# Stacked keys and queries in another row layout: 32 rows a part, three key and three query transfers a batch

## The chip, the cores and the metric

The kernel runs on one core of one Trainium2 chip. The metric is the device time of one execution in microseconds (us). Names of engines: PE is TensorE (PEld its weight load), DVE VectorE, ACT ScalarE, POOL GpSimd, SP SyncE, which here issues every DMA of the first stage.

## What is computed

The reference is one transformer block over 16 sequences of 112 tokens of width 256. First a cross attention with 16 heads of width 16 against a context of 375 tokens, then a mixture-of-experts attention with 8 heads and 8 experts, which the change doesn't touch. Cut to the part that matters:

```python
q = _split_heads(layernorm(x) @ Wq.T + bq)      # 16 heads x 112 x 16
k = _split_heads(ctx @ Wk.T + bk)               # 16 heads x 375 x 16
v = _split_heads(ctx @ Wv.T + bv)
scores = einsum('bhqd,bhkd->bhqk', q, k)
scores = scores * tau[b] + delta[b, k]
p_attn = softmax(scores / sqrt(16))
x = x + (p_attn @ v, heads joined) @ Wo.T + bo
x = x + mixture_of_experts_attention(layernorm(x))
```

## The kernel before, in words

There are three blocks one after the other: `cross_block` (the cross attention, to about 441 us), `attend_block` and `output_block`. Only the first is changed. It works on one batch (sequence) after another, 16 in all, in a software pipeline: step b does the last part of batch b-1 and b-2, the softmax part of batch b, the row maxima of batch b+1 and the projections of batch b+2, and loads for b+3. The steps run from -2 to 17. Each engine has its own hand-written list of a step's work, told by u = 0 to 11 (scores_t and softmax of a batch come in 12 pieces), and semaphores tie the lists together.

Products are made in three single-pass matmuls of a high part (rounded to fp32r) and a low part: high x low, low x high, high x high. For the scores these three are one matmul: high and low parts of the keys are stacked in rows of the contraction, in `kst` (kh, kl, kh), those of the queries in `qst` (qh, qh, ql), with two more rows that add delta, and for the transposed scores rows that subtract the row maximum. Eight pairs of heads (HALF = 8) share a stack; one head of a pair is in the first half, the other in the second. There are three slots of `kst` and `qst`, used in turn.

Before, the first half's rows stand at 0 to 49 and the second's from 64 on (`r = 64 * half + DK * j`, DK = 16), the queries of the other half's rows are zero, and memsets at the start put the zeros there (`clear` on POOL for slots 1 and 2, DVE for slot 0). `stack_k` (L186, L188) sends each half in three transfers of 16 rows, each 188 KB, and a transfer of delta rows; `stack_q` (L204) sends six transfers of 56 KB. `maxima` (L210) sends the negated row maxima of half n of the eight (mx0 or mx1) in two transfers. One step thus issues eight, six and four such transfers.

Who makes and who needs these things, with the lines of the profile:

- POOL: `c_low` (L277), the low part of the context; `q_low` (L287); `v_split` (L300 to L304) for the second block; `inverse_root` (L281, L308).
- ACT: `softmax` (L400), `k_high` (L363), `q_high` (L369), `max_high` (L375), `c_high` (L351), and copies out of PSUM (L381 and others).
- DVE: `maximum` (L524), the row maxima of the scores; `k_low` (L457); `q_scaled` (L474); `attended` (L495, L497); `max_low` (L464), which releases `maxima` on SP; `norm` (L453), `x2_norm` (L515), `values` (L485).
- PE: `scores` (L655), which waits at g = 0 for all the stacks of its batch; `scores_t` (L682), which waits at u = 0 for mx0 and at u = 6 for mx1; `k_project`, `v_project` (L591); `output_project` (L724); transposes (L597, L671, L707); `weighted` (L698).

SP's step is: load_values(b+1), load_ctx(b+3), load_x(b+3), store_x2(b-2), stack_k(b+2, 0), maxima(b, 1), stack_k(b+2, 1), stack_q(b+2), at b = 14 the four loads of `qk_full` for the second block (L243), store_x1(b-1), maxima(b+1, 0), load_residual(b). All are on one queue.

Of the kernel before, what the change touches and what calls it, by code (L numbers as in the profile page):

```python
# [16 lines left out]
F32 = mybir.dt.float32  # L17
# [16 lines left out]
UN = 4 * NC  # L34
RING = 8
S_AT = (1, 2, 4, 5, 7, 8, 10, 11)
# [8 lines left out]
ROW_D = 3 * DK  # L45
ROW_M = 64 + ROW_D + 2
ROWS_S = ROW_M
# [41 lines left out]
def cross_block(nc, t, dr):  # L89
# [5 lines left out]
    with ExitStack() as ctx:  # L95
# [9 lines left out]
        for n in plain:  # L105
# [7 lines left out]
        keep_hi = sb("keep_hi", [4 * QUAD, 1])  # L113
        cst = sb("cst", [128, KD, SKP])
# [5 lines left out]
        qf = sb("qf", [128, KD, S])  # L120
        qh = sb("qh", [128, KD, S], F32R); ql = sb("ql", [128, KD, S], F32R)
# [4 lines left out]
        nm = sb("nm", [S, 2, 2, QUAD]); nmd = sb("nmd", [S, 2, 2, 2, QUAD])  # L126
        mr = sb("mr", [4 * QUAD, S], F32R)
        mx = [sb(f"mx{n}", [4 * QUAD, S], F32R) for n in range(2)]
# [11 lines left out]
            "wk_in", "wq_in", "wv_in", "wo_in", "small_in", "w_hi", "w_lo", "d_q", "d_hi", "d_lo", "d_out", "tau", "consts", "keep", "zeros0", "zeros1", "zeros2", "v_ones", "fixed", "blank",  # L140
            "vst_in", "v_hi", "v_lo",
# [11 lines left out]
        def has(b):  # L153
            return 0 <= b < B

        @block.sync
        def _(sp):
# [16 lines left out]
            def stack_k(b, half):  # L174

                sp.wait_ge(s["k_lo"], 2 * b + half + 1)
                if b >= 3:
                    sp.wait_ge(s["st_sc"], UN * (b - 2))
                else:
                    sp.wait_ge(s[f"zeros{b}"], 2)  # L180
                    if half == 0:
                        fixed_rows(b)
                slot = kst[b % 3]
                for j, part in enumerate((kh, kl, kh)):
                    r = 64 * half + DK * j
                    sp.dma_start(slot[r:r + DK].bitcast(F32), part[:, half].bitcast(F32)).then_inc(s[f"k_in{half}"], 16)  # L186
                r = 64 * half + ROW_D
                sp.dma_start(slot[r:r + 2].bitcast(F32), spread(dscr[0:2, b, :], 1, HALF)).then_inc(s[f"k_in{half}"], 16)  # L188

            def fixed_rows(b):  # L190

                sp.dma_start(kst[b][ROW_M:ROW_M + 4].bitcast(F32), spread(dscr[2:6, 0, :], 1, HALF)).then_inc(s["fixed"], 16)
                for half in range(2):
                    r = 64 * half + ROW_D
                    sp.dma_start(qst[b][r:r + 2, :, S * half:S * half + S].bitcast(F32), spread(dscr[2:4, 0, 0:S], 1, HALF)).then_inc(s["fixed"], 16)

            def stack_q(b):
                sp.wait_ge(s["q_hi"], b + 1)
                sp.wait_ge(s["q_lo"], b + 1)
                slot = qst[b % 3]  # L200
                for half in range(2):
                    for j, part in enumerate((qh, qh, ql)):
                        r = 64 * half + DK * j
                        sp.dma_start(slot[r:r + DK, :, S * half:S * half + S].bitcast(F32), part[:, half].bitcast(F32)).then_inc(s["q_in"], 16)  # L204

            def maxima(b, n):
                sp.wait_ge(s["m_lo"], 2 * b + n + 1)
                for half in range(2):
# [16 lines left out]
            def step(b):  # L225
                if has(b + 1):
                    load_values(b + 1)
                if has(b + 3):
                    load_ctx(b + 3)
                    load_x(b + 3)  # L230
                if has(b - 2):
                    store_x2(b - 2)
# [1226 lines left out]
```

## Time and profile before

| | |
|---|---|
| timed runs, three | 1362.5, 1358.0, 1362.0 us; median 1362.04 us |
| the profiled execution | 1359.2 us, its span 1357.3 us |
| busy share of the span | PE 86%, PEld 72%, DVE 69%, ACT 35%, POOL 14% |
| mean granted TensorE clock | 0.941 of full speed |
| DMA | 147 MB in 148161 packets, mean 108 GB/s |
| first block | about 0 to 441 us, 16 batches |

The span is the time from the first to the last instruction of one profiled execution. Idle time of an engine costs something only where the next thing on the path waits for it; what released a waiting instruction stands behind an arrow in the rows. In rows in order of time the columns are start in us, duration in us, engine, line, operation, output and inputs, shape, count, and in brackets the idle time ahead and what ended it. In rows of stretches they are the stretch, its length, then busy us (and instructions) of PE, PEld, DVE, ACT and POOL, then the granted TensorE clock (1.00 is 2.4 GHz, 0.50 is 1.2 GHz), the mean busy share of the 16 DMA engines, and GB/s.

### The profile page before, as it was taken

The numbers are of one execution on the slowest core, as the hardware profiler recorded it, in microseconds if no ns is written. First come the engines' busy times: TensorE is split into PE (matmuls) and PEld (weight loads), VectorE is DVE, ScalarE is ACT, GpSimd is POOL, SyncE is SP. The second block draws the span as 40 slices with busy tenths as digits, with TensorE's granted clock in tenths as the row PEclk, the third lists the DMA queues.
The fourth block names the chain that finished last, engine by engine and source line by source line (L and its number), as shares of the span: only waits on it lengthen the run. The fifth ranks groups of instructions, "written<-read, shape, count | busy, mean of one in ns | idle before, by whom it ended". The sixth has DMA issues, their size and how long they took to land. (4 is left out here: it accounts for less than half of the span.)

```text
span 1357.3 us, 24150 instructions
## 1 busy us (share of the span) xinstructions
PE 1170.1 (86%) x7888; PEld 982.7 (72%) x7888; DVE 937.8 (69%) x2148; ACT 471.1 (35%) x1139; POOL 195.5 (14%) x178
## 2 busy tenths in 40 slices
PE   3577777887776699999999999999937999999998
PEld 2466666676654678787878787878726788888887
DVE  5646666666753766666666666666649988898897
ACT  2234344343433323232323232323224344344343
POOL 4212322223221320000000000000035200000000
PEclk9778999888988899999999999999969999999999
DMA  6655666666551310101010101010248466756753
GB/s 128 116 94 123 118 106 134 116 131 114 116 111 53 125 38 10 49 21 37 20 37 21 37 22 36 22 36 22 92 169 286 166 226 227 232 193 224 222 188 116
DMA packets 148161, 147.12 MB, mean 108 GB/s; under 512 B 48364, under 2 KB 143232, under 8 KB 147072
## 3 DMA queue, kind: packets, MB, share of 16 engines
q1 hardware_dynamic: 148096, 146.27, 41.5%
q8 instruction: 38, 0.62, 0.2%
q14 instruction: 27, 0.22, 0.1%
HBM read 106.37 MB, written 15.65 MB: 90 GB/s over the span
## 5 line engine op out<-in xcount | busy, mean ns | idle before, releaser
L1357 PE MATMUL ps<-c_ow,c_wh 128*128 (+1 forms) x896 | 322.0, 403 | 35.8 <-DVE c_wl L1306 35.8
L1054 DVE SCALAR_TENSOR_TENSOR b_vacc<-ps,b_gate,b_vacc 112x128 f32<-112x128 f32 x896 | 246.4, 344 | 129.9 <-ACT b_vacc L955 82.2
L1358 PE MATMUL ps<-c_ow,c_wl 128*128 (+1 forms) x896 | 253.8, 283 | 0.0
L1357 PEld LDWEIGHTS ps<-c_ow,c_wh 128*128 128x128 f32 x896 | 171.4, 191 | 80.6 <-issue 37.9
L1135 PE MATMUL ps<-v_hi,b_x2v 128*112 128x512 f32 x640 | 210.9, 398 | 0.0
L524 DVE TENSOR_REDUCE a_nm<-ps 112x2 f32<-112x750 f32 x128 | 119.8, 936 | 131.3 <-PE ps L655 129.6
L1288 ACT CAST c_wh<-ps 128x512 fp32r<-128x512 f32 x224 | 130.9, 587 | 196.3 <-DVE ps L1312 163.1
L1312 DVE TENSOR_TENSOR ps<-c_cx,c_gb 128x512 f32<-128x512 f32 x224 | 171.0, 786 | 17.3 <-DMA c_gb<-gscr 17.1
L400 ACT ACTIVATE a_pf<-ps 125x448 f32<-125x448 f32 x192 | 101.8, 539 | 213.4 <-PE ps L682 213.0
L1358 PEld LDWEIGHTS ps<-c_ow,c_wl 128*128 128x128 f32 x896 | 172.4, 192 | 0.0
L1306 DVE TENSOR_TENSOR c_wl<-ps,c_wh 128x512 fp32r<-128x512 f32 x224 | 153.6, 688 | 24.0 <-ACT c_wh L1288 15.5
L1135 PEld LDWEIGHTS ps<-v_hi,b_x2v 128*112 128x112 f32 x640 | 112.2, 175 | 35.2
L1135 PE MATMUL ps<-v_lo,b_x2v 128*112 128x512 f32 x320 | 127.0, 397 | 0.0
L1135 PE MATMUL ps<-b_late_hi,b_x2v 128*112 128x512 f32 x384 | 124.9, 393 | 0.0
L682 PE MATMUL ps<-a_qst,a_kst 128*125 128x224 f32 x384 | 86.5, 317 | 43.1 <-DMA a_qst<-a_mx 42.9
L955 ACT ACTIVATE b_vacc<-ps,b_gate 112x128 f32<-112x128 f32 x128 | 48.0, 376 | 190.8 <-PE ps L1135 190.8
L682 PEld LDWEIGHTS ps<-a_qst,a_kst 128*125 128x125 f32 x384 | 64.9, 203 | 56.6 <-issue 49.0
L655 PE MATMUL ps<-a_kst,a_qst 114*112 114x376 f32 x256 | 71.6, 362 | 36.4 <-DVE a_nm L524 34.3
L900 POOL TENSOR_TENSOR b_att<-b_att,b_rden 112x896 f32<-112x896 f32 x16 | 26.9, 1683 | 465.6 <-DVE b_rden L1036 465.6
L1115 PE MATMUL ps<-b_x2a,b_qk_hi 128*128 128x224 f32 x512 | 87.6, 276 | 0.0
L1135 PEld LDWEIGHTS ps<-b_late_hi,b_x2v 128*112 128x112 f32 x384 | 67.0, 174 | 22.0
L1115 PEld LDWEIGHTS ps<-b_x2a,b_qk_hi 128*128 128x128 f32 x512 | 79.0, 195 | 0.0
(154 smaller groups left out, 1736.1 us busy)
## 6 DMA issues: line engine op xcount, KB each, us to landing
c_gb<-gscr SPq DMA_DIRECT2D x56, 1024.0 KB, 5.0
a_kst<-a_kh SPq DMA_DIRECT2D x64, 188.0 KB
cscr<-b_cs SPq DMA_DIRECT2D x32, 224.0 KB, 2.5
c_stage<-in_ow SPq DMA_DIRECT2D x7, 1024.0 KB, 9.2
c_cx<-cscr SPq DMA_DIRECT2D x7, 1024.0 KB, 5.7
a_cst<-in_ctxT SPq DMA_DIRECT2D x16, 376.0 KB, 4.2
a_kst<-a_kl SPq DMA_DIRECT2D x32, 188.0 KB
v_lo_full<-in_vw SPq DMA_DIRECT2D x16, 320.0 KB, 3.6
```

Of the source, the lines that this page charges most:

```text
L400: a.activation(pf[n % RING][:], PS[0:KC, 2 + n % 2, 0:4 * S], ACT.Exp).then_inc(s["p"], 1)
L524: v.tensor_reduce(nm[:, n, :, g % QUAD], PS[0:S, 0:2, 0:SK], AX.X, ALU.max, negate=True).then_inc(s["mx"], 1)
L655: m = mm(PS[0:S, half, 0:SKP], qst[b % 3][0:ROWS_S, g, S * half:S * half + S], kst[b % 3][0:ROWS_S, g], start=True, stop=True)
L682: m = mm(PS[0:KC, 2 + n % 2, j * 2 * S:(j + 1) * 2 * S], kst[b % 3][:, i, KC * c:KC * c + KC], qst[b % 3][:, i], start=True, stop=True)
L1054: ins = v.scalar_tensor_tensor(out=vacc[:, h], in0=PS[0:S, u % 4, k * P:(k + 1) * P], scalar=gate[:, G * odd + h, e:e + 1], in1=vacc[:, h] ...
L1115: m = mm(PS[:, 5 - i % 2, 2 * j * S:2 * (j + 1) * S], l[:, k, c], x2a[:, r, k], start=(n == 0), stop=(n == 5))
L1135: m = mm(PS[0:S, u % 4], x2v[:, l, k], expert_columns(r, k, h, half * 512), start=(n == 0), stop=(n == 5))
L1288: a.copy(wh[q][:], w[q]).then_inc(s["w_hi"], 1)
L1306: v.tensor_tensor(wl[q][:], w[q], wh[q][:].bitcast(F32), ALU.subtract).then_inc(s["w_lo"], 1)
L1312: v.tensor_tensor(w[q], spread(cx[slot][:, h], 1, 2), gb[odd][:, 2 * q:2 * q + 2], ALU.mult).then_inc(s["w"], 1)
L1357: mm(PS[:, 4 + 2 * slot + i], wh[q][:, e, r], ow[:, he], start=(first and e == 0), stop=False, skip_group_check=True)
L1358: m = mm(PS[:, 4 + 2 * slot + i, 0:D], wl[q][:, e, r], ow[:, he, 0], start=False, stop=False, skip_group_check=True)
```

## The change

Within `cross_block`:

- The stacks have rows of both halves together: each part has 32 rows (ROWS_P = 2 * DK), parts at 0, 32 and 64, delta rows at 96 and 97 and the rows of the maxima at 98 and 99. A contraction takes 98 rows in `scores` and 100 in `scores_t`, instead of 114 and 128. The order of the weights' columns (`woven`) is changed to suit.
- `stack_k` sends both halves at once: three transfers of 376 KB and one of delta rows, when k_low of both halves is done. `stack_q` sends three transfers, of rows twice as long. `maxima` sends one transfer.
- The zeros that keep the halves apart now come with the queries: `q_scaled` writes 2 * S columns a row, multiplied by a `tau_half` that is tau/4 in the partitions of one half and 0 in the others. `qf`, `qh`, `ql` are twice as wide. The memsets of the stacks and their semaphores are gone.
- The order on SP: maxima(b, 1) stands ahead of stack_k, load_values(b+1) at the end of the step, the loads of `qk_full` after that. On the other engines the order within a step is as before, now written as a plain list.
- The prologue: x is loaded first, biases bv and bo later under a semaphore of their own; DVE does stats(0) and norm(0) at once; ACT rounds wk and wv before delta; POOL takes inverse_root(0) ahead of c_low(0), and inverse_root(1) ahead of c_low(1).

The diff, cut to its core:

```diff
-ROW_D = 3 * DK
-ROW_M = 64 + ROW_D + 2
-ROWS_S = ROW_M
+ROWS_P = 2 * DK
+ROW_D = 3 * ROWS_P
+ROW_M = ROW_D + 2
+ROWS_T = ROW_M + 2
...
-            def stack_k(b, half):
-
-                sp.wait_ge(s["k_lo"], 2 * b + half + 1)
+            def stack_k(b):
+
+                sp.wait_ge(s["k_lo"], 2 * b + 2)
...
                 for j, part in enumerate((kh, kl, kh)):
-                    r = 64 * half + DK * j
-                    sp.dma_start(slot[r:r + DK].bitcast(F32), part[:, half].bitcast(F32)).then_inc(s[f"k_in{half}"], 16)
-                r = 64 * half + ROW_D
-                sp.dma_start(slot[r:r + 2].bitcast(F32), spread(dscr[0:2, b, :], 1, HALF)).then_inc(s[f"k_in{half}"], 16)
+                    r = ROWS_P * j
+                    sp.dma_start(slot[r:r + ROWS_P].bitcast(F32), part[:].bitcast(F32)).then_inc(s["k_in"], 16)
+                sp.dma_start(slot[ROW_D:ROW_D + 2].bitcast(F32), spread(dscr[0:2, b, :], 1, HALF)).then_inc(s["k_in"], 16)
...
             def stack_q(b):
                 sp.wait_ge(s["q_hi"], b + 1)
                 sp.wait_ge(s["q_lo"], b + 1)
-                slot = qst[b % 3]
-                for half in range(2):
-                    for j, part in enumerate((qh, qh, ql)):
-                        r = 64 * half + DK * j
-                        sp.dma_start(slot[r:r + DK, :, S * half:S * half + S].bitcast(F32), part[:, half].bitcast(F32)).then_inc(s["q_in"], 16)
+                if b >= 3:
+                    sp.wait_ge(s["st_sc"], UN * (b - 2))
+                for j, part in enumerate((qh, qh, ql)):
+                    r = ROWS_P * j
+                    sp.dma_start(qst[b % 3][r:r + ROWS_P].bitcast(F32), part[:].bitcast(F32)).then_inc(s["q_in"], 16)
 
             def maxima(b, n):
                 sp.wait_ge(s["m_lo"], 2 * b + n + 1)
-                for half in range(2):
-                    r = ROW_M + 2 * half
-                    sp.dma_start(qst[b % 3][r:r + 2, QUAD * n:QUAD * n + QUAD, S * half:S * half + S].bitcast(F32),
-                                 mx[n][2 * QUAD * half:2 * QUAD * half + 2 * QUAD, :].bitcast(F32)).then_inc(s[f"m_in{n}"], 16)
+                sp.dma_start(qst[b % 3][ROW_M:ROW_M + 2, QUAD * n:QUAD * n + QUAD].bitcast(F32), mx[n][:].bitcast(F32)).then_inc(s[f"m_in{n}"], 16)
...
             def step(b):
...
+                on(b + 3, load_ctx)
+                on(b + 3, load_x)
+                on(b - 2, store_x2)
+                on(b, maxima, 1)
+                on(b + 2, stack_k)
+                on(b + 2, stack_q)
+                on(b - 1, store_x1)
+                on(b + 1, maxima, 0)
+                on(b, load_residual)
+                on(b + 1, load_values)
                 if b == B - 2:
...
             g.memset(half_pow[:], -0.5).then_inc(s["consts"], 1)
             g.memset(vf[0][:], 1.0).then_inc(s["v_ones"], 1)
-            pool.wait_ge(s["consts"], 1)
-            c_low(0)
-            inverse_root(0)
-            clear(1)
-            q_low(0)
...
+            pool.wait_ge(s["consts"], 1)
+            inverse_root(0)
+            c_low(0)
...
                 for m in range(KD):
-                    v.tensor_scalar(qf[:, m], PS[:, 4, m * S:(m + 1) * S], bq[:, m:m + 1], tau4[:, b:b + 1],
-                                    ALU.add, ALU.mult).then_inc(s["qf"], 1)
+                    v.scalar_tensor_tensor(out=qf[:, m].rearrange("p (h s) -> p h s", h=2), in0=spread(PS[:, 4, m * S:(m + 1) * S], 1, 2),
+                                           scalar=bq[:, m:m + 1], in1=spread(tau_half[:, b], 2, S), op0=ALU.add, op1=ALU.mult).then_inc(s["qf"], 1)
...
+            v.memset(tau_half[:], 0.0).then_inc(s["tau"], 1)
             v.memset(PS[:, 5], 0.0).then_inc(s["blank"], 1)
-            v.memset(kst[0][:].bitcast(F32), 0.0).then_inc(s["zeros0"], 1)
-            v.memset(qst[0][:].bitcast(F32), 0.0).then_inc(s["zeros0"], 1)
...
+            stats(0)
+            norm(0)
+            weights_low(0)
```

## Rows read from the trace of the kernel before

**Rows 1.** Busy times by stretch, two steady steps of the first block.
```profile
202.00:226.50 24.50, 19.40 (x192) 16.95 (x191) 15.52 (x33) 9.59 (x22) 6.56 (x8) 0.88 0.64 118
226.50:250.10 23.60, 18.50 (x192) 15.96 (x191) 15.69 (x33) 9.60 (x22) 6.55 (x8) 0.93 0.67 122
```

**Rows 2.** TensorE in order of time, one step, and the end of a late step.
```profile
226.22 0.41 PE L597 MATMUL ps<-ident,a_x 112*128 112x112 f32 x2 [0.63 <-DVE a_x L515]
226.48 0.45 PE L682 MATMUL ps<-a_qst,a_kst 128*125 128x224 f32 x2
...
236.00 0.38 PE L597 MATMUL ps<-ident,a_af 112*128 112x112 f32 x2 [0.35 <-DVE a_mx L464]
238.47 0.64 PE L682 MATMUL ps<-a_qst,a_kst 128*125 128x224 f32 x2 [2.09 <-DMA a_qst<-a_mx]
238.91 0.44 PE L591 MATMUL ps<-a_wv_hi,a_cl 128*125 128x256 f32 x1
...
241.49 1.28 PE L724 MATMUL ps<-a_wo,a_at 128*112 128x256 f32 x4
...
245.21 0.36 PE L591 MATMUL ps<-a_wv_hi,a_cl 128*125 128x256 f32 x1
...
246.00 0.60 PE L682 MATMUL ps<-a_qst,a_kst 128*125 128x224 f32 x4
...
392.88 0.67 PE L682 MATMUL ps<-a_qst,a_kst 128*125 128x224 f32 x4 [0.66 <-DMA a_qst<-a_mx]
```

**Rows 3.** SyncE's issues in order of time.
```profile
223.89 1.35 SPq L210 DMA_DIRECT2D a_qst<-a_mx  x2
...
235.88 1.36 SPq L210 DMA_DIRECT2D a_qst<-a_mx  x2
237.34 0.60 SPq L186 DMA_DIRECT2D a_kst<-a_kh  x1
```

**Rows 4.** VectorE, GpSimd and ScalarE in order of time, the same step.
```profile
224.24 1.78 POOL L277 TENSOR_TENSOR a_cl<-a_cst,a_ch 128x752 fp32r<-128x752 f32 x1 [1.15 <-ACT a_ch L351]
224.86 1.31 DVE L515 TENSOR_SCALAR a_x<-a_xb,a_mv,a_rstd 112x256 f32<-112x256 f32 x1
226.09 0.40 DVE L453 TENSOR_SCALAR a_xn<-a_xin,a_mv,a_rstd 112x256 f32<-112x256 f32 x1
...
230.88 0.53 ACT L381 COPY a_od<-ps 128x448 f32<-128x448 f32 x1
...
234.59 0.66 POOL L287 TENSOR_TENSOR a_ql<-a_qf,a_qh 128x224 fp32r<-128x224 f32 x1 [8.57 <-ACT a_qh L369]
...
235.55 0.31 DVE L464 SCALAR_TENSOR_TENSOR a_mx<-a_mr,a_keep_hi,ps 16x112 fp32r<-16x112 f32 x1
```

**Rows 5.** Stretches of one us: loads, stacked keys twice, end of the stacked queries.
```profile
229.00:230.00 1.00, 1.00 (x45) 0.82 (x33) 1.00 (x2) 0.46 (x2) 0.00 (x0) 1.00 1.03 396
...
233.00:234.00 1.00, 1.00 (x11) 0.98 (x8) 0.00 (x0) 0.29 (x1) 0.00 (x0) 1.00 1.13 131
...
241.00:242.00 1.00, 1.00 (x6) 0.88 (x5) 0.00 (x0) 0.00 (x0) 0.00 (x0) 0.51 1.03 107
...
244.00:245.00 1.00, 1.00 (x30) 0.82 (x20) 1.00 (x3) 0.00 (x0) 0.00 (x0) 1.00 1.22 148
```

**Rows 6.** The prologue and step 0 in order of time.
```profile
12.86 0.68 PE L591 MATMUL ps<-a_ch,a_wk_lo 128*128 128x376 f32 x1 [12.86 <-DVE a_wk_lo L574]
...
13.77 2.60 POOL L311 MEMSET a_kst<- 128x3008 f32 x1
...
13.96 4.08 DVE L453 TENSOR_SCALAR a_xn<-a_xin,a_mv,a_rstd 112x256 f32<-112x256 f32 x1 [0.56 <-POOL a_rstd L281]
...
35.15 0.94 PE L655 MATMUL ps<-a_kst,a_qst 114*112 114x376 f32 x2 [2.08 <-DMA a_qst<-a_ql]
...
63.13 1.37 SPq L210 DMA_DIRECT2D a_qst<-a_mx  x2
...
69.54 0.73 PE L682 MATMUL ps<-a_qst,a_kst 128*125 128x224 f32 x2 [6.00 <-DMA a_qst<-a_mx]
```

More of the change, by code:

```diff
@@ L154, in has, with on @@
             return 0 <= b < B
+        def on(b, work, *args):
+            if has(b):
+                work(b, *args)
         @block.sync
@@ new lines, in maxima_twice @@
+            def maxima_twice(b, n):
+                if b:
+                    dve.wait_ge(s["mT"], 2 * (b - 1) + n + 1)
+                dve.wait_ge(s["mx"], 8 * b + 4 * n + 4)
+                v.tensor_copy(nmd[:, n], spread(nm[:, n], 1, 2)).then_inc(s["mxd"], 1)
+            def step(b):
+                on(b - 2, x2_low)
+                on(b + 1, maximum, 0)
+                on(b + 2, k_low, 0)
+                on(b + 1, maximum, 1)
+                on(b + 2, q_scaled)
+                on(b + 1, maximum, 2)
+                on(b - 1, attended)
+                on(b, max_low, 1)
+                on(b + 2, k_low, 1)
+                on(b + 1, maximum, 3)
+                on(b + 1, maxima_twice, 0)
+                on(b + 3, stats)
+                on(b + 1, maximum, 4)
+                on(b + 2, values, 0)
+                on(b - 1, residual_sum)
+                on(b + 1, maximum, 5)
+                on(b + 2, values, 1)
+                on(b + 1, max_low, 0)
+                on(b + 1, maximum, 6)
+                on(b - 1, x2_norm)
+                on(b + 3, norm)
+                on(b + 1, maximum, 7)
+                on(b + 1, maxima_twice, 1)
@@ L713, in attention_transpose @@
                     pe.wait_ge(s["m_lo"], 2 * (b + 1) + 2)
-                else:
+                elif has(b + 3):
+                    pe.wait_ge(s["qf"], 2 * (b + 3) + 2)
+                elif has(b - 1):
                     pe.wait_ge(s["x2_lo"], b)
@@ new lines, in step @@
+                on(b, scores_t, 0)
+                on(b + 2, k_project, 0)
+                on(b, scores_t, 1)
+                on(b + 1, scores, 0)
+                on(b + 2, x_transpose)
+                on(b - 1, weighted, 1)
+                on(b, scores_t, 2)
+                on(b + 1, scores, 1)
+                on(b + 2, q_project)
+                on(b, scores_t, 3)
+                on(b + 2, k_project, 1)
+                on(b - 1, weighted_transpose)
+                on(b, max_transpose, 1)
@@ new lines, in step @@
+                on(b, scores_t, 4)
+                on(b + 1, scores, 2)
+                on(b, scores_t, 5)
+                on(b + 1, scores, 3)
+                on(b - 1, attention_transpose)
+                on(b, scores_t, 6)
+                on(b + 2, v_project, 0)
+                on(b + 2, v_project, 1)
+                on(b - 1, output_project)
+                on(b, scores_t, 7)
+                on(b + 1, scores, 4)
+                on(b, weighted, 0)
+                on(b, scores_t, 8)
@@ L770, in _ @@
+                on(b + 1, scores, 5)
+                on(b + 1, max_transpose, 0)
+                on(b + 2, v_project, 2)
+                on(b, scores_t, 9)
+                on(b, scores_t, 10)
+                on(b + 1, scores, 6)
+                on(b, scores_t, 11)
+                on(b + 1, scores, 7)
+                on(b - 1, x2_transpose)
             for b in range(-2, B + 2):
```

299 lines of the change are left out of this document (104 added, 195 removed), and 1 row of the table s.

## The prediction, made before the change was run

> **What bounds the kernel now.** I read the busy times by stretch first, one stretch for each step of the first stage [rows 1]. A steady step takes 23.6 us, and 24.5 us where the granted clock is lower; no engine is full (PE 18.5 of 23.6 us, DVE 15.7, ACT 9.6, POOL 6.6), and the DMA share is 0.67. So a chain of waits bounds it, and the next view is TensorE in order of time [rows 2]. It has two holes a step. The large one is 2.09 us, ahead of scores_t of u=6 at 238.47: PE waits for the maxima of the second half (mx1) to land in the stacked queries. The small one is 0.63 us at 226.22: x2_transpose waits for DVE's x2_norm. SyncE's issues [rows 3] and the other engines [rows 4] give the causes. max_low ends at 235.86, two transfers of mx1 are issued from 235.88 in 1.36 us, and PE goes on at 238.47: 2.59 us after the first issue began, 1.23 us after both were out. And x2_norm takes 1.31 us from 224.86, where the same shape takes 0.40 us at 226.09; it ends at 226.17, 0.15 us after POOL's c_low (224.24 + 1.78 = 226.02). The maxima of the first half (mx0), issued at 223.89, would land at the same distance of 2.59 us, 226.48, just as the transposes of 226.22 end. Two things tie there.
>
> Last, the DMA by microsecond [rows 5]. Loads from HBM into 128 partitions move 396 GB/s; the stacked keys, which go from SBUF into 16 partitions, 107 to 131 GB/s; the end of the stacked queries, in packets of 448 B, 148 GB/s; all at a DMA share near 1.
>
> **The change, part by part.** The sum is made against the profiled execution: 1359.2 us with a span of 1357.3 us; the median of the timed runs, 1362.0, lies 2.8 us above it, within their spread of 4.5 us.
>
> (a) One maxima transfer for two. A pair of issues takes 1.36 us [rows 3], so one takes 0.68 us, and the wait at u=6 shortens by as much. The one transfer carries 16 packets of 448 B instead of 8 (bounds 0 and 0.3 us: nothing, as the latency dominates, or a quarter of the 1.23 us from issue to use); I take 0.1, nearer to nothing since a packet is a small part of any transfer in rows 5. That leaves 0.6 us x 16 batches = **-9.6 us** (-6 to -11). Nothing else is late there: the attention transposes end at 236.38 [rows 2], and v_project waits for a k_low that SP's next issue at 237.34 already has.
>
> (b) The same for mx0 hides behind x2_norm as long as c_low runs. In the last two batches there is none, PE waits for mx0 (0.66 us in the first of them [rows 2]) and the gain shows: **-1 us**.
>
> (c) SP's order. maxima(b,1) now stands ahead of all of stack_k, not between its halves. In a steady step the first half's keys are long through and mx1 pays nothing for them. In step 0 it pays: issued at 63.13, used at 69.54, 6.41 us instead of 2.59 [rows 6], with that half's keys just ahead in the queue. **-3.8 us** (-4 to 0).
>
> (d) The keys in one burst. Behind mx1 each step now sends keys (1155 KB), delta rows (48 KB) and queries (688 KB instead of 344, as each row now fills both halves' columns): 1.89 MB, where half the keys used to go ahead in a quiet stretch. Seven issues of some 0.6 us replace fourteen, so SP isn't the limit, and stack_k's new wait for both k_low costs it nothing, as mx1's own issue ends later. Behind the burst stand x1's store and mx0, and scores_t of u=0 waits for mx0. The first packet moves at about 237.8. What decides is the rate. At 127 GB/s, near the upper end of today's keys, the burst takes 14.9 us; at the loads' 396 GB/s 4.8 us. Small packets aren't the limit (448 B moves no slower than 1504 B), nor are the engines (they move 396 elsewhere); what differs between these rows is how many partitions are written, and that goes from 16 to 32. So I take twice today's rate, 250 GB/s: 7.6 us, drained at 245.4. mx0 is issued at about 246.8, so the burst costs **0 us**. That holds down to 184 GB/s (drained at 248.1, which lets mx0 land by 249.4, when x2_norm lets go). The Trainium skill bears on this: by "SBUF — State Buffer", Door 1: The DMA port swizzle, the port follows from bits 2 to 4 and 6 of the partition number, so that 16 adjacent rows reach 4 of 16 ports and 32 rows 8, with 109 and 218 GB/s as limits and 104 and 189 GB/s measured for 1 MiB. The trace's 107 to 131 GB/s agrees with the first; by the page's lowest figure the burst would be an estimated 10 us, drained at 247.8, and the term still 0.
>
> (e) Wider element work. q_scaled, q_high and q_low handle 448 columns instead of 224. q_low, 0.66 us, becomes some 1.1 us on POOL, since c_low on 752 columns takes 1.78 us; POOL is busy through that stretch already without DVE's chain slowing. q_high becomes 0.53 us, as the 128x448 copy on ACT [rows 4]; max_high behind it ends well before DVE, which is at attended, takes it up. q_scaled falls into DVE's wait for the next scores. Uncovered these would be 0.2 us each on the path to mx1. Stacks of 98 and 100 rows instead of 114 and 128 leave every column count, so PE's times stay. **0 us** (0 to +3).
>
> (f) The prologue. Gone are the memsets of the stacks, on DVE and on POOL (2.60 us for one of POOL's four), and a wait for two of the small loads. norm(0) took 4.08 us from 13.96 [rows 6] because a memset of POOL began at 13.77 and another followed; k_low stood behind it. "SBUF — State Buffer" of the Trainium skill, Who interferes with whom, says that the pair of ports that VectorE and GpSimd share goes to the one that starts first for its whole instruction; the row agrees. Now x is loaded first, norm(0) ends near 9.9 and the low part of wk near 10.5, so PE starts at 10.5 instead of 12.86. k_high waits for the delta rows in DRAM until about 14.4; from there the second k_low ends some 3.7 us earlier than now, near 20.7. The stacks follow: first packet at 22.8, 7.6 us by the rate of (d), 2 us to land, 32.4 instead of 35.15 when PE now starts scores. **-2.5 us** (-5 at 396 GB/s, +5 at 127).
>
> (g) The four loads of qk_full go out near 413, at the end of step 14, instead of right behind its mx1: 2.4 MB with load_values ahead, some 6 us at 396 GB/s, with mx1 of the last batch behind: **+1 us** (0 to 2). load_values itself, one place later, still lands 5 us ahead of v_split.
>
> Sum: -9.6 - 1 - 3.8 - 2.5 + 1 = -15.9. 1359.2 - 15.9 = 1343.3; with a little of the median's distance, 1344.
>
> **The rivals.** *The stacked transfers keep their rate (slower).* Then mx0 queues behind the burst: from mx1's issue 1.9 us to the first packet, 14.9 us of traffic, 1.1 us to land, 9.4 us from there to the next mx1 (226.48 to 235.88): 27.3 us a step against a mean of 24.0. In the 13 steps with stacks that is +43 us; with +4.6 in the prologue, -3.8 of (c), +1 of (g) and -2 of the last batches 1359.2 becomes 1402. It decides below 184 GB/s. For it: every transfer into few partitions moves at this rate here, and step 0 shows that maxima do queue behind keys. Against it: the argument of (d). Chance 0.16. *A rate in between*: at 160 GB/s the drain comes 1.5 us past the point, +20 us over 13 steps, 1363. 0.11.
>
> *The clock stays up.* After the large hole PE runs at 1.2 GHz: v_project's twelve matmuls take 2.58 us (238.91 to 241.49), where six take 0.79 us at 2.4 GHz (245.21 to 246.00) [rows 2]. Twelve would take 1.6, and with the output projection some 1.5 us a step are lost. If a hole of 1.4 us no longer brings the clock down, 16 x 1.5 = 24 us more are gained: 1320. Against it: the holes just before this one stay. 0.13.
>
> *The second issue isn't what PE waits for.* If the 2.59 us are one transfer's latency and the other ran beside it, (a) and (b) give nothing: 1354. 0.10.
>
> **How the numbers follow.** Forecast 1344: 0.50; slow rival 0.16; rates between 0.11; clock 0.13; no gain from (a) 0.10. The likeliest case's own range, from its bounds, is 1334 to 1352. The range 1320 to 1372 takes in the clock's case and rates down to some 150 GB/s, and leaves the slow rival out. A measurement tells about 0.3%, 4 us, from no change. Faster: 0.50 + 0.13 + 0.10 = 0.73; the rates between fall 0.07 on the same and 0.04 on slower, with the slow rival 0.20.
>
> **What would show it.** Right: the hole ahead of scores_t of u=6 at 1.4 to 1.5 us; stacked keys above 200 GB/s, the DMA quiet when mx0 is issued; the first matmul near 10.5, the first scores near 32.4; in step 0 mx1 used 2 us after its issue. Wrong: a wait of some 3 us for mx0 at u=0 in every step with the DMA busy up to it, or an unchanged 2.1 us at u=6.

## The result: 7.3% slower, and the profile after

The changed kernel takes 1460.18 us (median of 4 runs, 1456.96 to 1464.82) where the kernel before takes 1361.99 (1357.99 to 1362.50): a ratio of 1.0726, interval 1.0702 to 1.0750. The forecast was 1344, the range 1320 to 1372. The profiled execution took 1458.44 us with a span of 1456.5, against 1359.2 and 1357.3 before.

First the busy times by stretch, as in [rows 1]: two neighbouring steps of the changed kernel, then the thirteen steady steps of the first stage together, from the scores_t of u=0 at 93.74 to that at 485.32.

```profile
213.80:243.30 29.50, 19.21 (x190) 16.34 (x191) 14.95 (x32) 9.90 (x22) 7.02 (x8) 0.85 0.64 108
243.30:273.00 29.70, 22.61 (x190) 19.21 (x190) 14.95 (x32) 9.90 (x22) 7.02 (x8) 0.73 0.65 108
...
93.74:485.32 391.58, 279.84 (x2471) 237.76 (x2471) 192.57 (x411) 127.87 (x285) 88.90 (x102) 0.76 0.63 103
```

The same thirteen steps of the kernel before:

```profile
81.02:392.88 311.86, 245.52 (x2471) 211.73 (x2471) 202.80 (x411) 123.78 (x285) 82.86 (x102) 0.91 0.64 118
```

A step takes a mean of 30.1 us instead of 24.0. Over the thirteen steps the same 2471 matmuls keep PE busy 34.3 us longer (279.84 against 245.52), at a granted clock of 0.76 instead of 0.91, and PE idles 45.4 us more (111.74 against 66.34). So two things grew together: waiting, and slow matmuls behind the waits. TensorE in order of time, for [rows 2]:

```profile
227.31 0.45 PE L663 MATMUL ps<-a_qst,a_kst 100*125 100x224 f32 x2 [1.52 <-DMA a_qst<-a_mx]
...
227.84 0.28 PE L565 MATMUL ps<-a_wv_hi,a_ch 128*125 128x256 f32 x1
...
237.15 0.41 PE L571 MATMUL ps<-ident,a_x 112*128 112x112 f32 x2 [0.64 <-DVE a_x L489]
243.31 0.73 PE L663 MATMUL ps<-a_qst,a_kst 100*125 100x224 f32 x2 [5.74 <-DMA a_qst<-a_mx]
...
244.18 0.52 PE L565 MATMUL ps<-a_cl,a_wk_hi 128*128 128x376 f32 x1
...
258.42 0.41 PE L565 MATMUL ps<-a_wv_hi,a_ch 128*125 128x256 f32 x1
...
485.32 1.15 PE L663 MATMUL ps<-a_qst,a_kst 100*125 100x224 f32 x4 [4.38 <-DMA a_qst<-a_mx]
```

The hole ahead of scores_t of u=6, 2.09 us before, is 1.52: the change did there what it was meant to. But the transposes at 237.15 are followed by a hole that was not there at all: 5.74 us in which PE waits for mx0. It stands in each of the thirteen steps, from 2.96 to 5.81 us, 53.4 us together. Behind it k_project's matmul takes 0.52 us, where the granted clock is 0.50 (243.31 to 248.00), which is 1.2 GHz. Behind the hole of 1.52 us v_project's matmuls take 0.28 us in this step and 0.41 in the next (258.42). SyncE's issues, for [rows 3]:

```profile
225.29 0.66 SPq L208 DMA_DIRECT2D a_qst<-a_mx  x1
226.06 0.58 SPq L189 DMA_DIRECT2D a_kst<-a_kh  x1
...
234.82 0.65 SPq L208 DMA_DIRECT2D a_qst<-a_mx  x1
```

mx1 is issued at 225.29 and used at 227.31: 2.02 us (2.59 before). mx0 is issued at 234.82 and used at 243.31: 8.5 us. Between the two issues and their uses lies the burst of keys and queries. The DMA by stretch, for [rows 5]: the whole burst, two stretches of keys, and the microsecond behind the burst.

```profile
226.90:242.10 15.20, 8.40 (x93) 6.84 (x93) 8.52 (x21) 4.46 (x10) 4.40 (x5) 0.90 1.01 130
228.00:229.00 1.00, 1.00 (x11) 1.00 (x10) 0.00 (x0) 0.58 (x2) 0.98 (x2) 1.00 1.02 111
229.00:230.00 1.00, 1.00 (x8) 0.85 (x6) 0.00 (x0) 0.00 (x0) 0.00 (x0) 1.00 1.14 129
...
242.00:243.00 1.00, 0.00 (x0) 0.00 (x0) 0.00 (x0) 0.00 (x0) 0.00 (x0) 0.50 0.10 32
```

1.89 MB forecast, 130 GB/s over 15.2 us measured, the DMA full throughout and quiet (0.10) just before PE goes on. The keys, now written to 32 rows, move at 111 and 129 GB/s; written to 16 rows they moved at 107 and 131 [rows 5]. Twice as many rows brought nothing. The prologue, for [rows 6], in TensorE's order:

```profile
8.83 0.68 PE L565 MATMUL ps<-a_ch,a_wk_lo 128*128 128x376 f32 x1 [8.83 <-DVE a_wk_lo L534]
...
19.80 0.55 PE L565 MATMUL ps<-a_wv_hi,a_cl 128*125 128x256 f32 x1 [1.40 <-DVE a_kl L431]
...
38.55 0.94 PE L630 MATMUL ps<-a_kst,a_qst 98*112 98x376 f32 x2 [8.37 <-issue]
...
64.95 0.76 PE L663 MATMUL ps<-a_qst,a_kst 100*125 100x224 f32 x2 [11.32 <-DMA a_qst<-a_mx]
```

Everything up to the stacks is earlier than forecast (first matmul 8.83, second k_low just before 19.80), the first scores are later than before (38.55 against 35.15), and mx0 of the first batch, issued at 52.08 behind a whole burst, is used at 64.95.

**Where the 99.2 us of span went**: 12.7 before the scores_t of u=0 at 93.74 (81.02 before), 79.7 from there to that of 485.32 (391.6 us against 311.9), 6.8 behind it.

### The profile page after: what moved, and what is told of

It is laid out like the page before. It is cut to its first block and busy times, and to the rows that moved or that the text cites. A ratio compares the mean times of both kernels' runs of the same rounds, so it can differ in the third digit from the quotient of the medians.

```text
span 1456.5 us, 23966 instructions
## 1 busy us (share of the span) xinstructions
PE 1209.5 (83%) x7888; PEld 1014.0 (70%) x7888; DVE 919.7 (63%) x2148; ACT 476.3 (33%) x1139; POOL 194.1 (13%) x174
## 5 line engine op out<-in xcount | busy, mean ns | idle before, releaser
L1297 DVE TENSOR_TENSOR ps<-c_cx,c_gb 128x512 f32<-128x512 f32 x224 | 171.1, 787 | 17.9 <-DMA c_gb<-gscr 17.8
L663 PE MATMUL ps<-a_qst,a_kst 100*125 100x224 f32 x384 | 96.4, 347 | 100.1 <-DMA a_qst<-a_mx 99.7
L663 PEld LDWEIGHTS ps<-a_qst,a_kst 100*125 100x125 f32 x384 | 73.2, 226 | 118.2 <-issue 102.2
L630 PE MATMUL ps<-a_kst,a_qst 98*112 98x376 f32 x256 | 77.5, 387 | 42.6 <-DVE a_nm L498 34.2
```

What stands on the lines that cost most here:

```text
L630: m = mm(PS[0:S, half, 0:SKP], qst[b % 3][0:ROW_M, g, S * half:S * half + S], kst[b % 3][0:ROW_M, g], start=True, stop=True)
L663: m = mm(PS[0:KC, 2 + n % 2, j * 2 * S:(j + 1) * 2 * S], kst[b % 3][0:ROWS_T, i, KC * c:KC * c + KC], qst[b % 3][0:ROWS_T, i], start=True, ...
L1297: v.tensor_tensor(w[q], spread(cx[slot][:, h], 1, 2), gb[odd][:, 2 * q:2 * q + 2], ALU.mult).then_inc(s["w"], 1)
```

## The experiments

**Theory:** the fold, a transfer that writes the data of 128 partitions into fewer rows, several partitions to a row, keeps its rate whatever the number of rows, so the burst holds the engines until mx0's data are late. **Rivals:** the rate did rise and something else is late (SyncE's queue, the packets' size, the HBM side); or what costs is PE's clock and not the wait.

### 1. The rate of the copies by itself

This kernel holds nothing but copies. Each case is three transfers of 385 KB (1155 KB, a batch's keys), timed by a mark of DVE before and after. The cases as (out, in), comments added; N is 3:

```python
[(hb[j], src[:]) for j in range(N)],                              # to HBM
[(k16[16 * j:16 * j + 16], src[:]) for j in range(N)],            # 128 partitions -> 16 rows
[(k32[32 * j:32 * j + 32], src[:]) for j in range(N)],            # -> 32 rows
[(k64[j][:], src[:]) for j in range(N)],                          # -> 64 rows
[(wide[j][:], src[:]) for j in range(N)],                         # -> 128
[(wide[j][:], k32[32 * j:32 * j + 32]) for j in range(N)],        # 32 rows -> 128
[(k32[32 * j:32 * j + 32], hb[j]) for j in range(N)],             # HBM -> 32
[(k16[16 * j:16 * j + 16], hb[j]) for j in range(N)],             # HBM -> 16
[(wide[j][:], hb[j]) for j in range(N)],                          # HBM -> 128
[(k32[32 * j:32 * j + 32], k32[96:128]) for j in range(N)],       # 32 rows -> 32
[(k32[32 * (j % 3):32 * (j % 3) + 32], src[:]) for j in range(N)],  # third case, middle one issued by ScalarE
```

> Only copies: each case is three transfers of 385 KB issued back to back, with nothing else running, and VectorE marks the start and the end of each case. In order: SBUF to HBM; SBUF (128 partitions) into 16 rows, into 32 rows, into 64 rows, into 128 rows; SBUF 32 rows into 128 rows; HBM into 32 rows, into 16 rows, into 128 rows; SBUF 32 rows into 32 rows; and SBUF into 32 rows again with the middle transfer issued by ScalarE. The rest of the computation is left out. If the number of rows written sets the rate (the prediction's argument), 32 rows go at about twice the rate of 16 (some 125 and 250 GB/s), and HBM into 32 rows is as slow as SBUF into 32. If it is the copy from SBUF to SBUF itself, all of these go at 110 to 135 GB/s, also into 128 rows, 1155 KB take about 9.5 us plus 2 us, and HBM into 16 or 32 rows is faster than that.

DVE in order of time; the bracket is the time of the case that ends there, in the order above:

```profile
15.65 0.06 DVE L74 MEMSET mark<- 128x1 f32 x1 [4.47 <-DMA scr<-src]
27.93 0.06 DVE L74 MEMSET mark<- 128x1 f32 x1 [12.22 <-DMA k<-src]
39.55 0.06 DVE L74 MEMSET mark<- 128x1 f32 x1 [11.56 <-DMA k<-src]
51.10 0.06 DVE L74 MEMSET mark<- 128x1 f32 x1 [11.50 <-DMA k<-src]
55.80 0.06 DVE L74 MEMSET mark<- 128x1 f32 x1 [4.63 <-DMA wide<-src]
63.73 0.06 DVE L74 MEMSET mark<- 128x1 f32 x1 [7.88 <-DMA wide<-k]
71.08 0.06 DVE L74 MEMSET mark<- 128x1 f32 x1 [7.28 <-DMA k<-scr]
82.95 0.06 DVE L74 MEMSET mark<- 128x1 f32 x1 [11.82 <-DMA k<-scr]
88.42 0.06 DVE L74 MEMSET mark<- 128x1 f32 x1 [5.41 <-DMA wide<-scr]
95.92 0.06 DVE L74 MEMSET mark<- 128x1 f32 x1 [7.44 <-DMA k<-k]
107.57 0.06 DVE L78 MEMSET mark<- 128x1 f32 x1 [11.58 <-DMA k<-src]
```

From HBM the step from 16 to 32 rows is worth what the prediction hoped (11.82 to 7.28 us). From 128 partitions of SBUF it is worth 0.66 us (12.22 to 11.56), and 64 rows no more. Since 128 to 128 takes 4.63 and 32 to 32 takes 7.44, neither the source nor the number of rows is slow by itself; their combination is. By "SBUF — State Buffer" of the Trainium skill, Door 1: The DMA port swizzle, the rate follows from the ports that the rows reach; the HBM cases agree (11.82, 7.28), the fold onto 32 and 64 rows does not (11.56, 11.50), and the measurement decides.

### 2. Which property of the fold

Again nothing but copies, eight cases:

1. 128 partitions into 32 adjacent rows, three transfers
2. the same in twelve transfers, each of 32 adjacent partitions
3. the same in twelve transfers, each of every fourth partition
4. 128 partitions into 32 rows that lie four partitions apart, `(rows[j][0:128:4], src[:])`
5. from HBM in packets of 3008 B into 32 rows
6. six transfers, each of 64 adjacent partitions
7. as the kernel before: six transfers into 16 rows each
8. the queries, 688 KB

> Only copies again, each case 1155 KB (the last 688 KB) with nothing beside it, marked by VectorE. In order: (1) SBUF 128 partitions into 32 rows in three transfers, as before 11.5 us; (2) the same bytes in twelve transfers, each from 32 adjacent partitions into the same 32 rows; (3) twelve transfers, each from every fourth partition, which is the layout of the changed kernel; (4) 128 partitions into 32 rows that lie four partitions apart; (5) HBM, rows padded so that packets stay 3008 B, into 32 rows; (6) six transfers of 64 partitions into 32 rows; (7) the six transfers of 188 KB of the kernel before; (8) the query transfers of the changed kernel. If the pairing of source partitions with rows within one transfer is what keeps the rate down (many source partitions going to neighbouring rows at the same moment), (2) and (3) take 7.5 to 9 us and (4) 5 to 8, and (5) 7.3. If it is the packet of 3008 B, (2), (3) and (5) take 11.5 as (1). If SBUF as a source is what is slow, (5) alone is fast. (7) takes 11 to 12.5 in any case, (8) 6 to 7.

```profile
20.21 0.06 DVE L61 MEMSET mark<- 128x1 f32 x1 [11.69 <-DMA k<-src]
29.45 0.06 DVE L61 MEMSET mark<- 128x1 f32 x1 [9.18 <-DMA k<-src]
38.93 0.06 DVE L61 MEMSET mark<- 128x1 f32 x1 [9.42 <-DMA k<-src]
43.71 0.06 DVE L61 MEMSET mark<- 128x1 f32 x1 [4.72 <-DMA rows<-src]
51.77 0.06 DVE L61 MEMSET mark<- 128x1 f32 x1 [8.00 <-DMA k<-in_scr]
...
73.86 0.06 DVE L61 MEMSET mark<- 128x1 f32 x1 [11.74 <-DMA k<-src]
81.24 0.06 DVE L63 MEMSET mark<- 128x1 f32 x1 [7.32 <-DMA qd<-qsrc]
```

The same bytes from the same 128 partitions in packets of the same size to 32 rows take 11.69 us onto adjacent rows and 4.72 onto rows four apart: where the rows lie decides (the three transfers of case 4 go to the same 32 partitions in three tensors, those of case 1 to three groups of 32). It isn't the packets, as packets of the same size from HBM take 8.00 us into 32 adjacent rows (case 5). The old pattern takes 11.74 and the new one 11.69, so the new layout sends its keys as fast as the old, no faster. Twelve smaller transfers gain (9.18 in case 2, 9.42 in case 3), near what twelve issues of 0.6 us and the landing take anyway. Keys and queries together, 11.69 + 7.32, are 19.0 us with two latencies, in line with the 15.2 us of the burst. Why the fold onto neighbours is slow (how a transfer is dealt out to the 16 engines) no run here shows.

### 3. Undo the one burst, in the new layout

Keys again in two halves, now split by the index m within a row, so that each half still fills 32 rows; the first goes ahead of mx1, as before.

```diff
-                    sp.dma_start(slot[r:r + ROWS_P].bitcast(F32), part[:].bitcast(F32)).then_inc(s["k_in"], 16)
...
+                    sp.dma_start(slot[r:r + ROWS_P].rearrange("p (i m) s -> p i m s", m=2)[:, :, m].bitcast(F32), part[:, m].bitcast(F32)).then_inc(s[f"k_in{m}"], 16)
...
+                on(b + 2, stack_k, 0)
                 on(b, maxima, 1)
-                on(b + 2, stack_k)
+                on(b + 2, stack_k, 1)
```

> The changed kernel, with the keys sent in two halves again (heads of even and of odd index, 32 rows each), the first as soon as its k_low is done and ahead of mx1. Behind mx1 1.27 MB are then left instead of 1.89. Queue theory at 121 GB/s: 10.5 us instead of 15.6, drained about 12.3 us after mx1's issue, just when mx0 is issued and needed: its wait falls from 4 us to under 1 us a step and the time to 1350 to 1370. If the time were lost elsewhere (wider element work, the clock), the kernel stays above 1420.

Measured 1378.75 us, ratio 1.0132 (1.0106 to 1.0158), clock 0.916. TensorE around mx0:

```profile
217.00 0.73 PE L666 MATMUL ps<-a_qst,a_kst 100*125 100x224 f32 x2 [1.50 <-DMA a_qst<-a_mx]
...
229.38 0.64 PE L573 MATMUL ps<-ident,a_x 112*128 112x112 f32 x2 [0.65 <-DVE a_x L491]
...
230.58 0.52 PE L567 MATMUL ps<-a_cl,a_wk_hi 128*128 128x376 f32 x1
```

The last of these in the kernel before, at the same place of the step:

```profile
226.94 0.33 PE L591 MATMUL ps<-a_cl,a_wk_hi 128*128 128x376 f32 x1
```

mx0's hole is gone, the 1.50 us at u=6 stay. So 81 of the 98 us are the place of half the keys; 17 us remain. k_project's matmul takes 0.52 us, where the kernel before takes 0.33: the granted clock is 0.50 there (230 to 232) against 1.00 (226.5 to 228), 1.2 GHz against 2.4.

### 4. The one burst alone, in the old layout

```diff
-                if has(b + 2):
-                    stack_k(b + 2, 0)
                 if has(b):
                     maxima(b, 1)
                 if has(b + 2):
+                    stack_k(b + 2, 0)
                     stack_k(b + 2, 1)
                     stack_q(b + 2)
```

> The kernel before, with one edit: SyncE sends mx1 ahead of both halves of the keys, so that all 1.55 MB of the stacks go in one burst behind it, in the old transfers of 16 rows. Queue theory at 125 GB/s: 12.4 us, drained about 14.5 us after mx1's issue where mx0 is needed at 14.2: 1 to 2 us of new wait a step, but mx1 of step 0 lands 3.8 us earlier: 1370 to 1390. If only the longer transfers or the doubled query bytes did the harm, it stays within 1355 to 1365.

One run: 1418.72, +57 us on 1361.78, clock 0.917. mx0's holes appear here too, 1.15 to 2.9 us. That was more than expected; the order of the queue alone does more than half of the damage. The other 41 us come with the wider queries, 688 KB instead of 344 in the same burst, and the rest of the change; no run parts these.

### 5. SyncE's queue, or the engines behind it

The maxima are issued by ScalarE, whose queue holds nothing else. The first two cuts below are from SyncE's step, which keeps its waits; the others are from ScalarE's.

```diff
-                on(b, maxima, 1)
+                on(b, maxima_ready, 1)
...
-                on(b + 1, maxima, 0)
+                on(b + 1, maxima_ready, 0)
...
                 on(b, softmax, 5)
+                on(b, maxima, 1)
...
                 on(b + 3, c_high)
+                on(b + 1, maxima, 0)
```

> The changed kernel, with both maxima transfers issued by ScalarE instead of SyncE, so that they stand in another queue; SyncE keeps its waits and all other transfers. If mx0 is late because it stands behind the burst in its queue, it now lands 2 to 4 us after its issue; the stacks still land late, so the scores of the next batch wait for the queries instead (about 2 to 4 us later than they want), and the step gets 1 to 3 us shorter: 1420 to 1450. If all queues share the engines packet by packet in such a way that a later transfer waits anyway, mx0 is as late as now and the time stays at 1460.

One run: 1455.23. ScalarE in order of time, then TensorE:

```profile
236.85 0.62 ACTq L374 DMA_DIRECT2D a_qst<-a_mx  x1
```

```profile
242.58 0.73 PE L668 MATMUL ps<-a_qst,a_kst 100*125 100x224 f32 x2 [2.75 <-DMA a_qst<-a_mx]
```

Issued by another engine, mx0 still takes 5.7 us from issue to use. The DMA share is 0.96 in the microsecond from 240 and 0.17 in that from 241, so the burst ends near 241.2, and mx0 is used 1.4 us later. This step has the shortest of the thirteen holes for mx0; they are 2.75 to 6.78 us and 55.9 us together, where they were 53.4. It is not the order of SyncE's issues that holds it back but the DMA that the burst fills.

### 6. Fewer bytes, and more transfers

The first run leaves out the third part of the keys from batch 3 on, and with it that part's product.

```diff
-                for j, part in enumerate((kh, kl, kh)):
+                for j, part in enumerate((kh, kl, kh) if b < 3 else (kh, kl)):
```

> The changed kernel with the third copy of the keys (the high part against the queries' low part) sent for the first three batches only; later batches use stale rows, so that product is left out of the computation. The burst behind mx1 falls from 1.89 to 1.51 MB, 3.1 us less at 122 GB/s. If mx0 waits for the end of the burst, its wait falls from a mean of 4.1 us by that to about 1 us in each of the 13 steps, and with less time at the lower clock the kernel comes to 1400 to 1420. If the wait has another cause it stays at 1460.

One run: 1413.47; holes of 0.9 to 3.4 us, none in some steps. 385 KB less, some 3 us of burst, return 47 us over thirteen steps, 3.6 a step: nearly one for one, as a queue would have it. The second run keeps all bytes and sends each part in four transfers, by case 3 of the second set of copies:

```diff
-                    sp.dma_start(slot[r:r + ROWS_P].bitcast(F32), part[:].bitcast(F32)).then_inc(s["k_in"], 16)
+                    for i in range(QUAD):
+                        sp.dma_start(slot[r:r + ROWS_P, 2 * i:2 * i + 2].bitcast(F32), part[i:128:QUAD].bitcast(F32)).then_inc(s["k_in"], 16)
```

> The changed kernel, with each part of the keys sent in four transfers of every fourth partition instead of one transfer of 128: the same bytes into the same rows, twelve issues (7.2 us) for three. By the copies alone, twelve such take 9.4 us where three take 11.7, both with their 2 us of latency; here the queries' 7.3 - 2 us come behind. If the slow copy is what keeps the burst long, it is drained 2 us earlier, mx0's wait falls by 2 us, and the time to 1420 to 1440. If the number of issues is what counts, SyncE is busy until 11 us after mx1's issue and the queries land later: 1460 or more.

1432.30, ratio 1.0529 (1.0493 to 1.0566): 28 us back with the same bytes into the same rows, though SyncE now issues sixteen times instead of seven. mx0's holes are 1.25 to 5.35 us, 38.8 us together instead of 53.4.

### 7. The last 17 us: the order of the loads

Experiment 3 with load_values and the loads of qk_full back in their old places of SyncE's step:

```diff
+                on(b + 1, load_values)
                 on(b + 3, load_ctx)
...
+                if b == B - 2:                    # the four loads of qk_full
                 on(b - 1, store_x1)
                 on(b + 1, maxima, 0)
                 on(b, load_residual)
-                on(b + 1, load_values)
-                if b == B - 2:                    # the four loads of qk_full
```

> The changed kernel with the keys in two halves and, besides, SyncE's order of the kernel before throughout: load_values at the start of a step and the loads of qk_full ahead of x1's store. Only the layout, the single maxima transfer, the wider queries and the prologue are left of the change. Queue theory: mx1 of the last batch no longer stands behind 2.4 MB of loads (its wait falls from 4.3 to 1.5 us), 1374 to 1377 instead of 1378.8. If the wider queries or the clock cost what is left over the kernel before, it doesn't come below 1362.

1378.47, ratio 1.0122 (1.0086 to 1.0158): nothing. In the last batch mx1's hole fell from 4.26 to 1.44 us, as it should, and another place gave it back: in step 0, where mx1 stands behind half the keys in both versions, its hole grew from 1.59 to 4.71 us. So the order of the loads isn't the 17 us either. Ten steady steps of this run, and ten of the kernel before, each from one x2_transpose to that of ten steps on:

```profile
102.81:358.75 255.94, 210.67 (x1901) 182.21 (x1901) 149.44 (x321) 98.34 (x220) 70.08 (x80) 0.80 0.69 125
```

```profile
105.96:345.39 239.43, 188.42 (x1901) 162.85 (x1901) 157.25 (x321) 95.60 (x220) 65.53 (x80) 0.91 0.65 120
```

The same 1901 matmuls keep PE busy 22.3 us longer, at a granted clock of 0.80 instead of 0.91, and PE idles 5.7 us less (45.27 against 51.01), as one transfer of the maxima saves 0.57 us a step. So the new layout waits less and is slower all the same: what is left over the kernel before is slow matmuls.

### 8. Work in the hole

Here v_project(0) and (1) stand ahead of scores_t of u=6, in the hole, instead of behind it; once on experiment 7, once on the kernel before.

```diff
-                on(b, scores_t, 6)
                 on(b + 2, v_project, 0)
                 on(b + 2, v_project, 1)
+                on(b, scores_t, 6)
```

> The kernel of the run before (halves, order back), with v_project of two thirds of the values ahead of scores_t of u=6 on TensorE instead of behind it, so that its twelve matmuls fill the hole in which TensorE waits for mx1. If the clock's fall after that hole is what eats the gains, the hole is gone, v_project runs at 2.4 GHz, and a step is 2 to 3 us shorter: 1330 to 1345. If only the waiting time counts: 1.4 us x 16 less, 1350.

> The kernel before with the same one edit on TensorE (v_project ahead of scores_t of u=6). Same theory: a hole of 2.1 us filled by 1.4 us of work at the full clock: 1325 to 1340; if the clock plays no part, 1340 to 1345. It should be within 10 us of the run on the new layout, since the layout as such costs nothing.

1347.79 (ratio 0.9911, 0.9874 to 0.9949; clock 0.945) and 1347.11 (ratio 0.9893, 0.9864 to 0.9921; clock 0.954). The first is 31 us faster than without the move, the second 15 us faster than the kernel before. Both are slower than expected, and the times alone do not tell the clock from the waiting; the traces do: in the first, v_project's matmuls take 0.28 us in every steady step. With the hole filled the two layouts are equal within what the measurement can tell: the new one in this order neither costs nor gains, and the 17 us go with the clock. In the new layout PE now waits for mx0 in most steps, 0.3 to 0.95 us behind x2_transpose, which it does not in the steady steps of the other.

### 9. More work, less time

A moved matmul fills a hole and keeps the clock; to part the two, this one moves nothing. Experiment 7, with twelve further matmuls of v_project in the hole, whose results are computed again behind it:

```diff
+                on(b + 2, v_project, 0, False)
+                on(b + 2, v_project, 1, False)
                 on(b, scores_t, 6)
                 on(b + 2, v_project, 0)
                 on(b + 2, v_project, 1)
```

> The kernel with keys in halves and the order back (1378.5), with twelve more matmuls on TensorE: v_project of two thirds of the values is done once ahead of scores_t of u=6 and again behind it, where the result is counted. Nothing is taken off the path. If only waits and work count, the time is 1378 or some us more. If the fall of the clock after the hole is the cost, the second v_project runs in 1.4 us instead of 2.6 and the output projection too, 1.5 us x 14 less: about 1355 to 1362.

1345.24, ratio 0.9869 (0.9840 to 0.9899), clock 0.949. First TensorE in experiment 7, without the extra matmuls:

```profile
216.31 0.38 PE L573 MATMUL ps<-ident,a_af 112*128 112x112 f32 x2 [0.35 <-DVE a_mx L440]
218.21 0.45 PE L666 MATMUL ps<-a_qst,a_kst 100*125 100x224 f32 x2 [1.51 <-DMA a_qst<-a_mx]
...
220.70 0.42 PE L567 MATMUL ps<-a_wv_hi,a_ch 128*125 128x256 f32 x1
220.91 1.61 PE L710 MATMUL ps<-a_wo,a_at 128*112 128x256 f32 x4
```

Then with them:

```profile
227.12 0.38 PE L573 MATMUL ps<-ident,a_af 112*128 112x112 f32 x2 [0.34 <-DVE a_mx L440]
...
229.06 0.40 PE L666 MATMUL ps<-a_qst,a_kst 100*125 100x224 f32 x2
...
230.61 0.28 PE L567 MATMUL ps<-a_wv_hi,a_ch 128*125 128x256 f32 x1
230.72 1.03 PE L710 MATMUL ps<-a_wo,a_at 128*112 128x256 f32 x4
```

From the attention transposes to the output projection 3.60 us instead of 4.60, and the output projection 1.03 instead of 1.61, though twelve matmuls were added and none taken away. What PE waits for at u=6 comes no earlier (it starts 1.94 us behind the transposes' start instead of 1.90), so the 33 us, more than the 16 to 23 that were expected, are the clock. By "TensorE: Matmul & The Clock Gate" of the Trainium skill, Loop structure matters more than you think, it is the order of the loop that decides whether the matmuls stay at the full clock. Experiments 7 and 8, which differ in that order alone, agree: v_project's matmuls take 0.42 us behind the hole and 0.28 in it. Here the order is the same and the hole is filled, with the same result, 0.28 us.

### 10. The next wait

On top, x2_norm stands ahead of the 7th maximum, so that it is done before c_low starts on POOL; the next batch's norm goes behind the 8th.

```diff
-                on(b + 1, maximum, 6)
                 on(b - 1, x2_norm)
-                on(b + 3, norm)
+                on(b + 1, maximum, 6)
                 on(b + 1, maximum, 7)
+                on(b + 3, norm)
```

> The kernel of the run before (halves, order back, filler matmuls), with DVE doing x2_norm ahead of the seventh maximum and the next norm behind the eighth, so that x2_norm runs before GpSimd's c_low starts. If x2_norm behind c_low is what hides the gain of mx0's single transfer at u=0, the 0.63 us hole there closes and 0.5 us a step is saved in 13 steps: 1338 to 1340. If something else is late at u=0, or the later maximum costs as much, it stays at 1345.

1342.84, ratio 0.9855 (0.9826 to 0.9883): the fastest version here, faster than both kernels, though its 2.4 us on experiment 9 are within what the measurement can tell. TensorE:

```profile
214.02 0.35 PE L573 MATMUL ps<-ident,a_x 112*128 112x112 f32 x2
215.06 0.45 PE L666 MATMUL ps<-a_qst,a_kst 100*125 100x224 f32 x2 [0.69 <-DMA a_qst<-a_mx]
```

The hole of 0.65 us ahead of the transposes is gone and one of 0.69 us for mx0 stands behind them: the tie that the prediction read in the trace of before.

## Why the prediction was wrong

**(d) failed, and it is what made the sign wrong.** Its step was: small packets aren't the limit, nor are the engines; what differs between the rows is how many partitions are written, so 32 rows move twice as fast as 16, 250 GB/s. Measured: 111 to 129 GB/s for the keys, 130 over the burst. Rows 5 compare loads from HBM into 128 partitions with a fold inside SBUF; they differ in source and fold as well as in the count of rows, and the step put it all on the count. Experiments 1 and 2 hold each fixed in turn, and the fold onto adjacent rows is what is slow. Its sentence "The trace's 107 to 131 GB/s agrees with the first", which is 109 GB/s, is loose too, as 131 lies above it.

**The slow rival was the mechanism, at too low a price: 1402 against 1460.** Its first 17.9 us, from mx1's issue to the scores_t of u=0, are nearly right: 18.0 from 225.29 to 243.31, a mean of 18.3 over the thirteen steps. The term that missed is the other 9.4 us, from there to the next mx1's issue, which it took from the trace of before. They were 11.5 and 12.1 in two neighbouring steps and a mean of 11.8:

```profile
213.82:225.29 11.47, 10.43 (x95) 9.26 (x95) 4.92 (x10) 5.43 (x12) 1.08 (x1) 0.80 0.31 102
```

```profile
226.48:235.88 9.40, 8.36 (x97) 7.43 (x95) 6.14 (x14) 5.48 (x13) 1.29 (x2) 1.00 0.83 189
```

PE idles 1.04 us in both, the changed kernel's and that of before. All the difference is busy time, at a granted clock of 0.80 behind the hole instead of 1.00; the rival put nothing on the clock. That is 2.4 us in each of thirteen steps, 31 of the 58 missing, and the first part's 0.4 us adds 5. The prologue is the next: the rival had +4.6 there and -3.8 for (c), and up to 93.74 it was +12.7, as it did not see that mx0 of the first batch stands behind a burst as well (64.95 instead of 53.77). The last 6.8 us lie behind the steps, where it had -1.

**(a) right in place and size.** The hole is 1.52 us, 0.57 less, where 0.6 was forecast; use follows 2.02 us after the issue. Experiments 3 and 7 have the shorter hole and are 17 us slower than the kernel before all the same: what it saves, 5.7 us in ten steps of experiment 7, is less than what the lower clock takes, 22.3.

**(b) right where the burst is gone.** In the changed kernel mx0's wait grew under the burst. In experiments 3 and 7 the holes of 0.66 and 0.46 us that the kernel before has for mx0 in the last two batches are gone, 1.1 us for 1 forecast; experiments 8 and 10 show that this wait can be the next to end last.

**(c) right.** mx1 of step 0 is issued at 74.24 and used at 76.26, 2.02 us instead of 6.41. Its 3.8 us were there and vanished in the rest of the prologue.

**(e) right.** q_low takes 1.13 us for 1.1 forecast and q_high 0.56 for 0.53; no wait in the steps is theirs.

**(f) near up to the stacks, wrong beyond.** First matmul at 8.83 for 10.5, second k_low ended at 19.7 for 20.7, the first scores at 38.55 for 32.4. The 6.15 us lie near the upper bound that was given for 127 GB/s, 7.5 us above the forecast: again the rate.

**(g) right.** mx1 of the last batch, issued at 515.87 behind the four loads, is used at 519.51: 3.64 us instead of 2.52 (419.43 to 421.95), +1.1 for +1.

**The clock rival** ("a hole of 1.4 us no longer brings the clock down") held in a few steps only. In the changed kernel v_project runs at 0.28 us a matmul right behind the hole in 4 of 14 steps (from 76.55, 107.82, 227.60 and 377.70) and falls to 0.41 in the other ten; in the steady steps of experiments 3 and 7 it comes to 0.41 or 0.42 in every one. So the length of this hole does not decide by itself. The clock as a whole fell, from 0.941 to 0.896. Its mechanism is real: it put 24 us on a clock that stays up at u=6, and experiment 9, which closes that hole with work thrown away, gained 33; in the old layout, experiment 8, filling it gained 15.

**The range.** It left the slow rival out with 0.16. The trace before had no transfer from SBUF into 32 rows, so the rate had no row on that side; both ends, 127 and 396, were named, and the chance should have leaned to the only rows with the same source, those of the keys themselves.

**A reading.** "It has two holes a step" names the two that a DMA or x2_norm ends. The step before has four more, of 0.35 to 0.82 us and 2.4 us together, in which PE waits for DVE's row maxima. No experiment was aimed at them.

## What to carry to other kernels

A transfer's rate was here a property of the pair, source partitions and destination partitions; where the trace has no transfer of the new pair, take the nearest with the same source, or measure it alone before building on it. Before merging small transfers into one burst, ask which later small transfer will stand behind it, and by when its data are due: 15 us of traffic cost 3 to 5.8 us of waiting a step at a place where the diff changed nothing. And a hole on TensorE cost more than its length here, so fill it, first with work that can be moved and even with work that is thrown away.

## What the runs showed of the hardware

- 1155 KB from 128 partitions of SBUF take 11.50 to 12.22 us onto 16, 32 or 64 adjacent rows, 4.72 onto 32 rows four apart, and 4.63 onto 128.
- Splitting such a fold into twelve transfers makes it faster (9.18 and 9.42 against 11.69 us), though each costs an issue of 0.6 us.
- A small transfer from another engine's queue, issued 4.4 us before a burst ends, lands only after it (issued 236.85, burst over near 241.2, used 242.58).
- Twelve useless matmuls a step made the kernel 33 us faster.
- The same 1901 matmuls of ten steps took PE 210.67 us at a granted clock of 0.80 and 188.42 at 0.91.

Open: why the fold onto adjacent rows is slow; why the clock of experiments 3 and 7 is lower than that of the kernel before (0.916 and 0.918 against 0.941) although their hole at u=6 is shorter; and why the clock falls behind the same hole in some steps and not in others. Rows four apart in the stacks themselves were not tried, as the kernel's matmuls take their rows from adjacent partitions.
